# Ten units of row maxima, not six, between the experts' second products, and none in the first four slots of layer 1

## The diff under test

The part of the first half's products that runs before the first unit shrinks from five chunks to three; then six units, each followed by one chunk of `fc1`, and four units, each followed by one tile of `fc2`. Slots 0 to 3 of layer 1 carry no unit; slot 4 carries unit 10 as before. The second image's `turn` and its chunks stand one slot later, except the last (V), which stays.

```diff
+MAXIMA_FIRST = (UNIT_LEAD, UNIT_LEAD + 4)
...
-            after[0, 1] = [("turn", l, 1, "a")]
-            after[0, 2] = [("qkv", l, 1, 0, 1)]
-            after[0, 3] = [("qkv", l, 1, 1, 2)]
-            after[1, 0] = [("qkv", l, 1, 2, 3)]
+            after[0, 2] = [("turn", l, 1, "a")]
+            after[0, 3] = [("qkv", l, 1, 0, 1)]
+            after[1, 0] = [("qkv", l, 1, 1, 2)]
+            after[1, 1] = [("qkv", l, 1, 2, 3)]
             after[1, 2] = [("qkv", l, 1, 3, QKV)]
...
-                  ("qkv", 1, 0, 0, QKV), ("fc2", 1, 0, 0, NT), ("fc1", 1, 1, 0, 5), ("max", B, 0),
-                  ("fc1", 1, 1, 5, 7), ("max", B, 1), ("fc1", 1, 1, 7, CHH)]
+                  ("qkv", 1, 0, 0, QKV), ("fc2", 1, 0, 0, NT), ("fc1", 1, 1, 0, 3)]
+            ahead = MAXIMA_FIRST[1] - NT
+            for u in range(ahead):
+                lo = 3 + (CHH - 3) * u // ahead
+                s += [("max", B, u), ("fc1", 1, 1, lo, 3 + (CHH - 3) * (u + 1) // ahead)]
 
             for j in range(NT):
-                s += [("max", B, 2 + j), ("fc2", 1, 1, j, j + 1)]
+                s += [("max", B, ahead + j), ("fc2", 1, 1, j, j + 1)]
             s += [("ln", 1, 1)]
...
+def unit_after(stage):
+
+    if stage[0] == "max":
+        return stage[2]
+    if stage[0] == "slot":
+        u = NT * stage[2] + stage[3] + UNIT_LEAD
+        return u if u >= MAXIMA_FIRST[stage[1] // B] else None
+    return None
+
+
 def unit_of(stage):
 
-    u = stage[2] if stage[0] == "max" else NT * stage[2] + stage[3] + UNIT_LEAD if stage[0] == "slot" else None
+    u = unit_after(stage)
     return u if u is not None and u < B * NH else None
...
-                if stage == ("max", B, UNIT_LEAD - 1):
+                if stage == ("max", B, MAXIMA_FIRST[1] - 2):
                     bring_table(ACT.Exp)
```

More of the change, by code:

```diff
@@ L155, in turns_pair @@
 def turns_pair(stage):
[L157 to L160, removed]
+    u = unit_after(stage)
+    return (NH * stage[1] + u) // 2 - 1 if u is not None and u % 2 == 0 and 2 <= u <= B * NH else None
 def m_landed(pair):
```

## The program it belongs to

```python
# both layers: attention with 16 heads of 9
h = _modulate(_ln(x), shift_a, scale_a)
qkv = (h @ w_qkv + b_qkv)                       # q, k, v: 16 heads each
attn = softmax(q @ k.T * 9 ** -0.5)             # 512 x 512 for each head
x = x + gate_a * ((attn @ v) @ w_proj + b_proj)
# layer 0: all four experts, weighted by cw
hmid = gelu(einsum('tc,ech->eth', xf, w1) + b1)
eo = einsum('eth,ehc->etc', hmid, w2) + b2
x = x + g_mlp * einsum('te,etc->tc', cw, eo)
# layer 1
x = x + gate_f * (gelu(h @ w_fc1 + b_fc1) @ w_fc2 + b_fc2)
```

## The kernel as it stood

| | |
|---|---|
| median of 3 runs | 412.06 us (409.19 to 434.77) |
| profiled execution | 407.91 us |
| its span | 405.8 us |
| mean granted TensorE clock | 0.974 |
| TensorE matmul busy | 353.0 us (87%) |
| VectorE busy | 297.2 us (73%) |
| ScalarE busy | 217.8 us (54%) |
| GpSimd busy | 108.9 us (27%) |
| chain that ended last | PE 48%, DVE 40%, issue 5%, DMA 3% |

### One profiled run, no edit

The page is one execution under the profiler, slowest core; times in us unless marked ns, Lnnn a source line. Parts: engine busy times, 40 slices in busy tenths (PEclk is TensorE's granted clock), DMA queues, the critical chain, the costliest instruction groups (busy, mean ns, idle before and its releaser), DMA issues.

```text
span 405.8 us, 6383 instructions
## 1 busy us (share of the span) xinstructions
PE 353.0 (87%) x2087; PEld 156.6 (39%) x2087; DVE 297.2 (73%) x845; ACT 217.8 (54%) x441; POOL 108.9 (27%) x202
## 2 busy tenths in 40 slices
PE   8799979888878888999999987839898888887996
PEld 5445322222222333685846625503132222322555
DVE  7971888999998755273498166796989998972733
ACT  2344127798878765406154230236778887786330
POOL 5409995886554000000000001111144221110000
PEclk9899998999999998999999999977999999999999
DMA  7034763256313000000001430000342000000001
GB/s 192 9 83 106 184 132 77 74 152 186 90 36 93 3 0 2 0 2 1 2 0 41 117 107 0 2 0 0 83 121 65 2 3 0 3 0 2 1 2 58
DMA packets 20491, 20.62 MB, mean 51 GB/s; under 512 B 6613, under 2 KB 17322, under 8 KB 20458
## 3 DMA queue, kind: packets, MB, share of 16 engines
q1 hardware_dynamic: 14366, 17.23, 15.8%
q0 software_dynamic: 4448, 2.14, 2.8%
q10 hardware_dynamic: 1644, 0.85, 0.7%
HBM read 15.84 MB, written 4.14 MB: 49 GB/s over the span
## 4 chain that ended last, share of the span: by engine, by line
PE 48%; DVE 40%; issue 5%; DMA 3%; ACT 2%; SPq 1%; DVEq 0%; ACTq 0%
DVE nmax L1058 22%; PE bank L1422 11%; PE bank L1406 8%; PE bank L1280 6%; PE bank L1450 4%; PE bank L1432 3%; PE bank L1487 2%; PE bank L1409 2%; DVE hN L750 2%; DVE hN L790 2%; PE bank L1469 2%; ACT prob L1230 1%; DMA Qs<-mT 1%; PE bank L1363 1%; PE bank L1329 1%
## 5 line engine op out<-in xcount | busy, mean ns | idle before, releaser
L1058 DVE TENSOR_REDUCE nmax<-bank 128x1 f32<-128x512 f32 x256 | 162.8, 681 | 29.8 <-PE bank L1450 29.1
L1230 ACT ACTIVATE prob<-bank 128x512 f32<-128x512 f32 x256 | 133.4, 602 | 37.2 <-PE bank L1469 30.0
L1450 PE MATMUL bank<-Ks,Qs 54*128 54x512 bf16 x256 | 83.3, 390 | 22.5 <-DVE nmax L1058 19.9
L1469 PE MATMUL bank<-Qs,Ks 56*128 56x512 bf16 x256 | 83.4, 391 | 10.4 <-ACT prob L1230 6.1
L658 POOL DMA_DIRECT2D Qs<-mT x32 | 17.6, 552 | 204.2 <-ACT mT L1237 204.2
L1280 PE MATMUL bank<-prob,Va 128*32 128x512 f32 x512 | 71.5, 634 | 0.1
L1211 ACT ACTIVATE big<-bank 128x512 f32<-128x512 f32 (+1 forms) x46 | 27.4, 597 | 58.8 <-PE bank L1409 58.8
L1450 PEld LDWEIGHTS bank<-Ks,Qs 54*128 54x128 bf16 x256 | 19.6, 94 | 94.0 <-DVE nmax L1058 75.3
L1422 PE MATMUL bank<-w,big 128*128 128x144 f32 (+1 forms) x320 | 43.8, 303 | 2.2 <-DVE nmax L1058 2.2
L1422 PEld LDWEIGHTS bank<-w,big 128*128 128x128 f32 (+1 forms) x320 | 37.5, 189 | 7.6 <-DVE nmax L1058 2.8
L1406 PE MATMUL bank<-hTb,w 128*128 128x512 f32 x72 | 37.0, 595 | 0.0
(11 more groups left out here) (178 smaller groups left out, 443.9 us busy)
## 6 DMA issues: line engine op xcount, KB each, us to landing
qk_parts<-prob SPq DMA_DIRECT2D x8, 192.0 KB
mod<-modulation SPq DMA_DIRECT2D x5, 288.0 KB, 4.3
Ks<-qk_parts SPq DMA_DIRECT2D x12, 108.0 KB
Qs<-qk_parts SPq DMA_DIRECT2D x24, 54.0 KB
Qs<-qk_parts SPq DMA_DIRECT2D x36, 36.0 KB
w<-in_L_cond_w_dram SPq DMA_DIRECT2D x3, 432.0 KB, 4.2
w<-in_L_cond_w_dram SPq DMA_DIRECT2D x4, 288.0 KB, 3.3
qk_parts<-staged SPq DMA_DIRECT2D x4, 192.0 KB
```

Source lines behind the costliest of these rows:

```text
L1058: V.tensor_reduce(nmax[:, half, q * NT + tile:q * NT + tile + 1], bank[:, :], AX.X, ALU.max, negate=True).then_inc(s_free, 1)
L1230: A.activation(probs[:, k % 2, j ^ 1, :], bank[:, :], ACT.Exp, scale=SCALE).then_inc(t_free, 1)
L1450: M.matmul(bank[:, :], Qs[b][rows, p, tile * P:(tile + 1) * P], Ks[b][rows, p, :], start=True, stop=True).then_inc(s_full, 1)
L1469: M.matmul(bank[:, :], Ks[b][rows, p, k * P:(k + 1) * P], Qs[b][rows, p, :], start=True, stop=True).then_inc(t_full, 1)
```

## Forecast, written ahead of the run

The prediction took VectorE to set the pace twice where the change acts. Products starting 7.7 us later against 8.8 us gained in the slots gave 1.1 us, 1.5 with clock recovery: 410.5 us, range 405.5 to 415.5.

## Measured

The edit cost 2.4% of the run time.

| | before | after |
|---|---|---|
| median | 411.19 us (4 runs, 409.19 to 434.77) | 421.46 us (4 runs, 414.98 to 433.48) |
| ratio, 95% interval | | 1.024 (1.017 to 1.031) |
| profiled execution, its span | 407.91, 405.8 us | 423.53, 421.4 us |
| its mean granted clock | 0.974 | 0.935 |
| VectorE busy | 297.2 us | 297.4 us |

The kernel became slower. The four executions after had clocks of 0.967, 0.954, 0.935 and 0.904 and took 414.98, 419.39, 423.53 and 433.48 us; the ratio leaves out those that a slower clock disturbed, the profiled one among them, and by the plain means of 414.98 and 419.39 and of 412.06, 409.19 and 410.32 us it would be 1.016. So the trace after shows two losses at once, and they have to be kept apart.

A forecast was written before the change was run, and what follows sets the result against it.

The forecast's parts named there:

- net gain: Over the experts' products and layer 1's first slots: 1.1 us faster, 1.5 allowing a little for clock recovery.
- the other side: At slot 10: second image's loads come late, TensorE stays at half clock through thinned slots; 5 us lost, 415.5 us.
- the likeliest case: Whole kernel: 410.5 us; within 2% of the time before, chance 0.91.
- its sum: Chunks through layer 1's first slots: products start 7.7 us later, slots gain 8.8, net 1.1 us faster.
- The cost among the chunks: Among the experts' chunks: six units at VectorE's rate make the second products start near 251.6 us, 7.7 later.
- The gain in the slots: Layer 1's first slots, from 263.2 us: thinned of maxima, they take 26.2 us for 35.0, a gain of 8.8.
- the half clock in the thinned slots: Layer 1's thinned slots: TensorE stays at half clock; with the late loads 5 us are lost, giving 415.5 us.

## Looking back

### Why the prediction was wrong

The forecast was 410.5 us, no change within 2%, on a net gain of 1.1 to 1.5 us. Measured: 421.46 against 411.19 us, ratio 1.024 (1.017 to 1.031). What moved, and where:

- **Main cause: the second image's loads arrive after the slot that needs them, which cost 4.9 of the 10.3 us.** The first ten slots grew shorter, but the loads hang on a chain that didn't: norm, transposes, chunks, splits, write to DRAM, loads. In an execution of the changed kernel with a mean clock of 0.971 (413.23 us) the last split ended at 297.43 us and the last load landed at 309.14, 11.7 us later; TensorE was ready for slot 10 at 305.7, 8.3 us behind that split where it had been 13.4 before. It waited 3.5 us (3.8 in the first trace), and then ran its matmuls at 0.60 us for 0.39, at a granted clock of 0.50 from 309.1 to 314.2 us. With those loads left out the stretch from slot 6 to slot 10 took 12.2 us and not 17.1. On that chip the executions with a mean clock above 0.96 averaged 412.8 us with the loads and 409.5 without them, beside 408.4 for the kernel before: the ratio went from 1.011, by these means, to 1.002 (0.997 to 1.008), and by the medians of all executions from 1.018 to 1.011. The prediction had this only in its sentence on the other side, at 5 us of loss, and left it out of the likeliest case. It had ended its sum at slot 7, three slots ahead of the place where the loads are needed: that is the step that failed, and 4.9 us stood there.
- **The cost among the chunks was sized well at full clock:** 7.7 us forecast, 8.3 measured (34.1 us for 25.8 from the first half's products to the second's).
- **The gain in the slots came where the clock stood.** From slot 0 to the transposes 11 us were to become 7.1, and in the one execution with the clock at 1.00 there they did (7.1 us). In five others (the changed kernel once more, without the loads, with dummy matmuls, with the chunks together, with both) it was 0.65 to 0.69 there, and the stretch took 8.8 to 9.2 us for the 11.5 of before: TensorE, idle for much of it before, now was busy 7.71 of 8.8 us at a low clock. From the transposes on, 22.0 us became 17.0, a gain of 5.0 where 4.9 were forecast.
- **So the trade without the wait gave, in the execution of 413.23 us, +8.3 + 1.3 - 2.7 - 5.0 = +1.9 us, not -1.1.** Of these 3.0 us 0.6 are the cost among the chunks, 1.3 the last tile of products, in which the clock fell, and 1.2 the slots ahead of the transposes at 0.69; the slots behind them gave 0.1 more than forecast. The prediction's sum had no term for a clock that falls before slot 0; the half clock in the thinned slots it had named, but only beside the loads, on the other side.
- **A second cause was not foreseen at all: the clock among the chunks and products.** The prediction charged six units there at VectorE's rate. In some executions TensorE's clock fell to half soon after unit 0, and then TensorE sets the pace: 28.3 us in the first trace after and 28.0 in the one without loads, for 19.9 at full clock, and 22.7 and 25.6 for 20.1 behind it (18.8 before). The two profiled executions of the changed kernel, 423.53 and 413.23 us, are 10.3 us apart, and 8.4 of these lie between unit 0 and the second half's first product. Of the eight executions of the changed kernel five had a mean clock under 0.956, of the 20 of the kernel before that ran beside the experiments two. Every hundredth of mean clock went with about 3 us (406.23 us at 0.983, 420.77 at 0.935, one kernel, without the loads). That this makes up the rest of the 10.3 us between the first medians is argued from these traces; no run held the clock and nothing else.

What stays open is why the clock falls in one execution and not in the next, and whether it's the units between the chunks that do it. With dummy matmuls between them the clock was 1.00 there in two traces (20.4 and 20.0 us), but 0.67 among the products behind, and two of five executions had a mean under 0.965. With the three chunks together all four executions had 0.958 or more, with the transposes and chunks at their old slots all four 0.951 to 0.955, and with the same units. The numbers of executions are small.

The other ways out didn't help. With the chunks together the loads were in time, but VectorE's splits fell into two slots, TensorE waited 4.2 us for reductions, and the ratio was 1.018 (1.010 to 1.027). With transposes and chunks at their old slots the loads were in time as well, and it was 1.032 (1.026 to 1.038). So moving the chunks alone traded the wait for another loss; only leaving the loads out showed what it cost. In this kernel the split steps only run between reductions, so the slots without reductions offer VectorE's free time to nobody: the norm runs there, the splits don't. With the chunks at their old slots VectorE stood idle for 11.1 us ahead of slot 4's first reduction, while the first chunk had been ready to split for 3.5 us.

Of the falling clock behind the wait, the Trainium skill says in "TensorE: Matmul & The Clock Gate", section "HAM oscillation — how this bites in real kernels", that a wait for a DMA between bursts of matmuls lets the clock drop, so that the next burst starts cold. By that rule, the trace agrees: 0.60 us a score matmul behind the 3.5 us wait, 0.39 ahead of it.

### What to carry to other kernels

When work is moved out of a stretch, follow the sum to the next point where something comes from outside, not to the end of the stretch: here the slots from the transposes to slot 6 got 5 us shorter, while the last split still came 18.5 us behind the transposes (18.2 before) and its write and loads took 11.7 us more, so that TensorE stood 3.5 us at the slot that needs them. Moving work off VectorE at one place has a use only if the work that waits behind it can run there; look at what drives it (here up to three steps after a reduction) before counting on the room. And a stage whose filler makes TensorE wait a little after each group should be priced at both clocks, with the executions' clocks listed beside their times.

### What the runs showed of the hardware

- In the first trace after, TensorE was busy 9.50 of the 10.1 us ahead of unit 0 at a granted 1.00. Then came two waits of 0.65 and 0.64 us; the clock fell to 0.50 (1.2 GHz) between 233 and 234 us and was 0.50 from there to 259.4, with TensorE busy 22.84 of 25.4 us. In the execution of 413.23 us it was busy 9.71 of the 10.1 us ahead of unit 0, its first two waits were of 0.4 and 0.6 us, and the same instructions ran at 1.00 throughout.
- The same 17 us from the transposes to slot 6 came out in three executions at clocks of 0.94, 0.96 and 1.00 as 17.0, 17.0 and 16.8 us, with TensorE busy 15.70, 15.60 and 14.95 of them: a small loss of clock cost 0.2 us there at most.
